# Attention 1 of a two-layer attention and expert kernel: scores made twice, by rows and transposed, from stacked fp32r halves

## The chip, the cores and the metric

The kernel runs on one core of a Trainium2 chip. The metric is the device time of one execution in microseconds, the median of the runs shown. Lower is better.

## The reference

x is 4 batches of 512 tokens with 256 features, ctx has the same shape. Two layers follow each other, and each adds an attention and a mixture of experts to x.

```
x = x + attention0(layernorm(x), ctx)
x = x + experts0(layernorm(x))              # 8 experts, the best 2, hidden 512
x = x + attention1(layernorm(x), ctx)
x = x + experts1(layernorm(x))              # 12 experts, the best 3, hidden 1024

attention1:                                  # 16 heads of 16 features
  q = (layernorm(x) @ Wq + bq) / 2 ; k = (ctx @ Wk + bk) / 2 ; v = ctx @ Wv + bv
  scores = q @ k.T per head, -inf above the diagonal
  out = softmax(scores) @ v, heads side by side, @ Wo + bo
```

## The kernel before

Everything that goes to memory between stages is fp32. In attention 1 a token block is a batch of 512 tokens, that is 4 tiles of 128 (`TB`). Each engine has its own program, ordered by hand and tied to the others by semaphores. The stages in order are attention 0, the routing of layer 0, `experts(0)`, attention 1 with the routing of layer 1 mixed in, and `experts(1)`. The expert stages take blocks of 256 tokens (`BT`) and split every fp32 operand into a high and a low fp32r part, so that three fp32r matmuls stand for one fp32 matmul (`PARTS`, L560 to L600).

Attention 1 goes through the batches in turn: `batch(0)`, a loop over batches 1 and 2, and `batch(3)`.

- **Front.** SyncE loads the experts' results (`gat`, L438) and the batch's ctx (`ctxT`, L328). VectorE adds the results to x (`combine`, L1347). TensorE makes keys (L627), values (L634), the transposes of the normalised x (L465) and queries (L647) in fp32. VectorE spreads the keys into `kz`, one copy per head that is zero outside the head's 16 rows (L1383), so that a score matmul can contract all 128 rows.
- **Per head.** `scores` (L651) makes for each query tile q one fp32 matmul of (q+1)*128 columns (L660), and adds the causal triangle by a bf16 matmul of the identity with a mask (L661). VectorE takes the negated row maxima (L1394), ScalarE the exponentials with the maximum as bias (L925). `turn_probs` transposes the ten 128x128 blocks on TensorE (L675), VectorE and ScalarE copy them out (L1402, L937).
- **Per 4 heads.** `values` multiplies by v, four heads side by side in four column groups of 32 (L685). A column of ones in v gives the row sums. ScalarE copies (L941), TensorE transposes back (L694), VectorE divides (`normalise`, L1404).
- **Border of a batch.** The heads are transposed (L719), projected (L726), added to x with the bias (L1437, L1440), normalised again (L1036 to L1054), gated (L471), and routed: `choose` (L1062) and `places` (L1107) on VectorE, `ranks` (L478) on TensorE. GpSimd scatters the rows (`scatter`, L984 to L992).

The order on TensorE is `scores(h+1)`, then `turn_probs(h)`, then a group's `values` and `turn_out` one head later. Score banks 0 to 2 and turned banks 3 to 5 are single, bank 6 holds the values, bank 7 serves the rest. Square root and exponential alternate on ScalarE, with a table load at each change. The last batch's routing is followed by the block table (`blocks`), and `experts(1)` starts when the rows have been scattered.

## Time and profile before

| | us |
|---|---|
| median of the runs (3 runs) | 1244.38 |
| lowest and highest | 1243.78, 1245.00 |
| the profiled execution's own time | 1246.43 |
| its span | 1244.6 |
| TensorE busy | 1058.4 (85% of the span) |
| VectorE busy | 885.5 (71%) |
| ScalarE busy | 692.1 (56%) |
| GpSimd busy | 268.6 (22%) |
| mean granted TensorE clock | 0.918 of 2.4 GHz |

PE is TensorE's matmul, PEld its weight load, DVE VectorE, ACT ScalarE, POOL GpSimd, SP SyncE. An fp32 matmul shows as two records, an fp32r, a bf16 one or a transpose as one. A record's mean time holds the pipeline's latency, so the cost of one among many is read from the start of a run of them to the start of what follows, its pitch. A busy share is an average over stages with different limits.

### The profile page before, as it was taken

Reading aid. Unit: us, or ns where it says so; the run is one execution under the profiler, and the core shown is the slowest. Engines: PE = TensorE matmul, PEld = TensorE weight load, DVE = VectorE, ACT = ScalarE, POOL = GpSimd, SP = SyncE. Lnnn points to the kernel's source line nnn. Section 1 sums busy time; section 2 is a strip of 40 time slices with the busy share of each in tenths; the row PEclk is TensorE's granted clock in tenths of the full one; section 3 lists DMA queues with packets and bytes.
Section 4 is the critical chain, followed back from the end, with each engine's and each line's share of the span. In section 5 each row is a group of like instructions: output and inputs, shape, how many; then the busy total and the mean of one; then the engine's idle time right before and its main releaser. Section 6 shows DMA issues by size and latency. Waiting matters only on the chain.

```text
span 1244.6 us, 24669 instructions
## 1 busy us (share of the span) xinstructions
PE 1058.4 (85%) x7470; PEld 883.2 (71%) x7470; DVE 885.5 (71%) x2173; ACT 692.1 (56%) x1314; POOL 268.6 (22%) x200
## 2 busy tenths in 40 slices
PE   4959419999958998998998993379999999999995
PEld 2545318999825665665666662279999999999995
DVE  2373739999856757657656755278889889889883
ACT  0525218888716645654664651256766767667672
POOL 0013041323300002101200301203334333233333
PEclk9866659999979999999999996589999999999998
DMA  6001077777440001001100101758787788888873
GB/s 211 25 14 57 4 232 220 239 233 228 146 177 1 1 13 53 23 1 45 42 0 17 53 1 46 243 178 236 222 244 227 226 241 235 233 224 228 242 195 69
DMA packets 122607, 165.63 MB, mean 133 GB/s; under 512 B 14593, under 2 KB 96642, under 8 KB 122562
## 3 DMA queue, kind: packets, MB, share of 16 engines
q1 hardware_dynamic: 102930, 134.25, 34.9%
q0 software_dynamic: 16128, 26.03, 8.8%
q10 hardware_dynamic: 3504, 4.80, 1.1%
q8 instruction: 22, 0.36, 0.1%
q14 instruction: 23, 0.19, 0.0%
HBM read 130.72 MB, written 34.32 MB: 133 GB/s over the span
## 4 chain that ended last, share of the span: by engine, by line
PE 63%; DVE 14%; issue 9%; DMA 7%; ACT 3%; POOL 3%; DVEq 1%; SPq 1%; POOLq 0%; ACTq 0%
PE bank L596 15%; PE bank L583 15%; PE bank L660 10%; PE bank L675 5%; PE bank L685 3%; DMA token_y<-ysb,desti 3%; POOL sorted_x L991 2%; DVE wup L1254 2%; PE bank L523 2%; PE bank L465 2%; PE bank L627 1%; PE bank L569 1%; DVE wdn L1260 1%; PE bank L726 1%; PE bank L504 1%
## 5 line engine op out<-in xcount | busy, mean ns | idle before, releaser
L583 PE MATMUL bank<-xT,wup 128*128 128x256 f32 x2232 | 282.7, 287 | 8.0 <-DVE xT L1265 8.0
L596 PE MATMUL bank<-wdn,hid 128*128 128x256 f32 x2232 | 283.3, 286 | 0.8 <-issue 0.8
L583 PEld LDWEIGHTS bank<-xT,wup 128*128 128x128 f32 x2232 | 277.1, 196 | 9.3 <-DVE xT L1265 4.0
L596 PEld LDWEIGHTS bank<-wdn,hid 128*128 128x128 f32 x2232 | 273.0, 193 | 1.1 <-issue 1.1
L1008 POOL DMA_INDIRECT out<-ysb,desti x70 | 140.9, 2012 | 310.5 <-ACT ysb L857 271.7
L991 POOL DMA_INDIRECT sorted_x<-xn,sloti x80 | 77.7, 972 | 536.0 <-DVE sloti L1129 513.4
L660 PE MATMUL bank<-regA,qT 128*128 128x512 f32 (+3 forms) x512 | 179.3, 473 | 8.1 <-ACT p L925 4.2
L842 ACT ACTIVATE hraw<-bank,bup 128x256 f32<-128x256 f32 x280 | 117.0, 474 | 117.7 <-PE bank L583 117.6
L1394 DVE TENSOR_REDUCE negmax<-bank 128x1 f32<-128x512 f32 (+3 forms) x256 | 117.3, 487 | 76.9 <-PE bank L661 73.7
L925 ACT ACTIVATE p<-bank,negmax 128x512 f32<-128x512 f32 (+3 forms) x256 | 120.5, 525 | 84.2 <-DVE negmax L1394 83.8
L1272 DVE TENSOR_TENSOR hid<-hraw,hid 128x512 fp32r<-128x512 f32 x186 | 128.8, 693 | 6.4
L817 ACT ACTIVATE wup<-wraw_up 128x1024 fp32r<-128x1024 f32 (+1 forms) x116 | 96.3, 882 | 52.6 <-DMA wraw_up<-in_up 52.6
L660 PEld LDWEIGHTS bank<-regA,qT 128*128 128x128 f32 x512 | 79.2, 195 | 61.6 <-issue 39.6
L1260 DVE TENSOR_TENSOR wdn<-wraw_down,wdn 128x1024 fp32r<-128x1024 f32 (+1 forms) x116 | 114.9, 1007 | 3.1 <-ACT wdn L824 2.6
L1254 DVE TENSOR_TENSOR wup<-wraw_up,wup 128x1024 fp32r<-128x1024 f32 (+1 forms) x116 | 112.2, 1008 | 2.8 <-ACT wup L817 2.8
L824 ACT ACTIVATE wdn<-wraw_down 128x1024 fp32r<-128x1024 f32 (+1 forms) x116 | 100.4, 886 | 2.3 <-DMA wraw_down<-in_L_ffn_Wdown 2.3
L569 PE MATMUL bank<-con,xsc 128*128 128x128 f32 x232 | 37.5, 286 | 68.6 <-DVE xsc L1295 36.6
L675 PE MATMUL bank<-con,p 128*128 128x128 f32 x640 | 82.0, 274 | 10.1 <-DVE pT L1402 7.1
L1271 DVE CAST hid<-hraw 128x512 fp32r<-128x512 f32 x186 | 79.9, 429 | 5.1 <-ACT hraw L842 2.9
L569 PEld LDWEIGHTS bank<-con,xsc 128*128 128x128 f32 x232 | 26.6, 145 | 73.2 <-DVE xsc L1295 41.0
L675 PEld LDWEIGHTS bank<-con,p 128*128 128x128 f32 x640 | 68.8, 141 | 13.5 <-issue 7.8
L1010 POOL DMA_INDIRECT token_y<-ysb,desti x46 | 49.8, 1082 | 123.4 <-DVE desti L1281 106.5
(186 smaller groups left out, 1172.6 us busy)
## 6 DMA issues: line engine op xcount, KB each, us to landing
wraw_up<-in_up SPq DMA_DIRECT2D x35, 1024.0 KB, 5.0
wraw_down<-in_L_ffn_Wdown SPq DMA_DIRECT2D x35, 1024.0 KB, 5.6
xsc<-sorted_x SPq DMA_DIRECT2D x58, 264.0 KB, 2.9
wraw_up<-in_up SPq DMA_DIRECT2D x23, 512.0 KB, 4.1
wraw_down<-in_dn SPq DMA_DIRECT2D x23, 512.0 KB, 4.4
bdn<-in_L_ffn_bdown SPq DMA_DIRECT2D x35, 128.0 KB, 4.7
ctxT<-in_ctxT SPq DMA_DIRECT2D x8, 512.0 KB, 4.4
gat<-token_y SPq DMA_DIRECT2D x4, 1024.0 KB, 9.6
```

The source lines that it names most:

```text
L583: last = pe.matmul(bank[1 + ch][:, m * BT:(m + 1) * BT], wup[par][:, w, c * L["H"] + h * P:c * L["H"] + (h + 1) * P], xT[par][:, v, c * BT ...
L596: last = pe.matmul(bank[5 + par][:, t * D:(t + 1) * D], hid[par][:, v, h * BT + t * P:h * BT + (t + 1) * P], wdn[par][:, w, h * D:(h + 1) ...
L660: pe.matmul(bank[part][:, at:at + w], qT1[:, c, q * P:(q + 1) * P], kz[:, h, 0:w], start=True, stop=False)
L675: last = pe.transpose(bank[3 + min(k, 2)][:, at + (q - k) * P:at + (q - k + 1) * P], src, ident)
L842: last = act.activation(hraw[ch % 2][:, m * BT:(m + 1) * BT], bank[1 + ch][:, m * BT:(m + 1) * BT], ACT.Gelu, bias=bup[par][:, h:h + 1])
L925: last = act.activation(p1[:, h % 2, QOFF[q]:QOFF[q] + w], bank[part][:, at:at + w], ACT.Exp, bias=negmax[:, h % 2, q:q + 1])
L991: pool.indirect_dma_start(sorted_x, bass.IndirectOffsetOnAxis(sloti[:, k, t:t + 1].bitcast(U32), 0), xn[:, t, :], None).then_inc(R["scatte ...
L1008: pool.indirect_dma_start(out, to, ys, None, compute_op=ALU.add).then_inc(M["y_stored"], 16)
L1254: dve.tensor_tensor(wup[par][:, 1, cols], raw(i, 0, par)[:, cols], wup[par][:, 0, cols].bitcast(F32), ALU.subtract).then_inc(M["up_ready"], 1)
L1260: dve.tensor_tensor(wdn[par][:, 1, cols], raw(i, 1, par)[:, cols], wdn[par][:, 0, cols].bitcast(F32), ALU.subtract).then_inc(M["down_ready ...
L1272: dve.tensor_tensor(hid[par][:, 1, cols], hraw[ch % 2][:, :], hid[par][:, 0, cols].bitcast(F32), ALU.subtract).then_inc(M["h_ready"], 1)
L1394: last = dve.tensor_reduce(negmax[:, h % 2, q:q + 1], bank[part][:, at:at + w], AX.X, ALU.max, negate=True)
```

## The change

Attention 1 is replaced on all five engines (`attention1()` on each), and written out without loops. Attention 0 and both expert stages keep their matmuls, and get buffers and semaphores of their own or shared in another way.

- **Stacked operands.** Queries and keys are split into high and low fp32r parts (`shi`, `slo`). SyncE writes them to `qk_rows` in HBM and reads them back by 12 DMAs per half batch of 8 heads (`stack`), so that each head has 48 rows: keys high, low, high over queries high, high, low. Two heads (a pair) sit at partitions 0 and 64. One fp32r matmul over 48 rows gives the head's score. `kz` is gone.
- **Scores by rows** (`scores`), for the maxima alone: 8 fp32r matmuls and 8 bf16 masks per pair. Each maxima instruction of VectorE covers both heads.
- **Scores transposed** (`scores_turned`), 5 pairs later (`LAG`): 50 rows, with two rows of ones under the keys and the negated maxima, high and low, under the queries. The maxima get there by a transpose per half batch and 4 DMAs (`stack_maxima`). 8 fp32r matmuls and 8 bf16 masks per pair, with the mask as weights. ScalarE's exponential of this goes straight to `pT`; the probabilities' transposes and their copies are gone.
- **Values** are multiplied as before. Everything else on TensorE goes through one bank, `spare`, one job at a time; a job waits until the one before has been read (`Spare`).
- **Moved.** The inverse standard deviation is made on GpSimd by a power (`rstd`), the biases of v and the output are folded and added to x on GpSimd (`add_bias`), normalised rows are transposed straight from `xn`. The projection and routing of a batch run among the pairs of the batch two later. Fronts run among the pairs of the batch before. Both first ctx loads are issued ahead of the four `gat` loads.

The core of the diff (the whole of it is some 1,170 lines):

```diff
+            spair = [scope.enter_context(nc.psum_tensor(f"spair{i}", [P, 2, 512], F32)) for i in range(2)]
+            sT = [scope.enter_context(nc.psum_tensor(f"sT{i}", [P, 512], F32)) for i in range(2)]
+            oacc = scope.enter_context(nc.psum_tensor("oacc", [P, 512], F32))
+            spare = scope.enter_context(nc.psum_tensor("spare", [P, 512], F32))
...
+            def write_rows(op, b):
+                split, written = ((q_split, q_written), (k_split, k_written))[op]
+                if b:
+                    sp.wait_ge(stack_odd, 192 * b)
+                sp.wait_ge(split, 2 * b + 2)
+                for hl, t in enumerate((shi, slo)):
+                    sp.dma_start(qk_rows[op, hl].rearrange("(c p) k -> p c k", p=P), t[:, :, :].bitcast(F32)).then_inc(written, 16)
+            def stack(half):
+                b = half // 2
+                sp.wait_ge(q_written, 32 * b + 32)
+                sp.wait_ge(k_written, 32 * b + 32)
+                if half >= 3:
+                    sp.wait_ge(sT_psum, 6 * (4 * (half - 3) + 4))
+                for dst, op, parts in ((kst, 1, (0, 1, 0)), (qst, 0, (0, 0, 1))):
+                    for row, hl in enumerate(parts):
+                        rows = qk_rows[op, hl, half % 2 * P:(half % 2 + 1) * P, :].rearrange("(r a d) k -> a d r k", a=2, d=DH)
+                        for a in range(2):
+                            at = a * 64 + row * DH
+                            sp.dma_start(dst[at:at + DH, half % 3, :, :].bitcast(F32), rows[a]).then_inc((stack_even, stack_odd)[half % 2], 16)
...
+                def scores(n, part):
+                    half, r = n // 4, n % 4
+                    if n % 4 == 0 and part == 0:
+                        pe.wait_ge((stack_even, stack_odd)[half % 2], 192 * (half // 2 + 1))
+                    k = 3 * n + part
+                    if k >= 2:
+                        pe.wait_ge(s_taken, k - 1)
+                    unit = spair[k % 2]
+                    tiles = ((3, 0),) if part == 0 else ((2, 0),) if part == 1 else ((1, 0), (0, 256))
+                    for q, at in tiles:
+                        for a in range(2):
+                            rows = slice(a * 64, a * 64 + KROWS)
+                            pe.matmul(unit[:, a, at:at + (q + 1) * P], qst[rows, half % 3, r, q * P:(q + 1) * P],
+                                      kst[rows, half % 3, r, 0:(q + 1) * P], start=(at == 0), stop=False)
+                    for q, at in tiles:
+                        for a in range(2):
+                            last = pe.matmul(unit[:, a, at + q * P:at + (q + 1) * P], ident_b[:, :], causal_b[:, :], start=False,
+                                             stop=(q == tiles[-1][0]))
+                    last.then_inc(s_psum, 1)
+                def scores_turned(m, part):
+                    half, r = m // 4, m % 4
+                    if m % 4 == 0 and part == 0:
+                        pe.wait_ge((nm_even, nm_odd)[half % 2], 64 * (half // 2 + 1))
+                        pe.wait_ge(ones_in, 64)
+                    for a in range(2):
+                        e = 2 * (3 * m + part) + a
+                        if e >= 2:
+                            pe.wait_ge(probs1, e - 1)
+                        rows = slice(a * 64, a * 64 + KROWS + 2)
+                        for k, at in ((part, 0),) if part < 2 else ((2, 0), (3, 256)):
+                            last = pe.matmul(sT[a][:, at:at + S - k * P], kst[rows, half % 3, r, k * P:(k + 1) * P],
+                                             qst[rows, half % 3, r, k * P:S], start=(at == 0), stop=False)
+                        for k, at in ((part, 0),) if part < 2 else ((2, 0), (3, 256)):
+                            last = pe.matmul(sT[a][:, at:at + P], causal_b[:, :], ident_b[:, :], start=False, stop=(part < 2 or k == 3))
+                        last.then_inc(sT_psum, 1)
...
+                for n in range(PAIRS + 2 * NPAIR - 2):
+                    s, b, m = n % NPAIR, n // NPAIR, n - LAG
+                    for part in range(3):
+                        if n < PAIRS:
+                            scores(n, part)
+                        if 0 <= m < PAIRS:
+                            scores_turned(m, part)
+                        if part == 0 and s in (0, 4) and 4 <= n <= PAIRS:
+                            turn_maxima(n // 4 - 1)
+                        if part == (1 if s in (0, 4) else 0) and n % 2 == 0 and 8 <= n <= PAIRS + 6:
+                            turn_out(n // 2 - 4)
+                        if s == 0 and part == 2 and 2 <= b:
+                            project(b - 2, 0)
+                            project(b - 2, 1)
+                        if s == 1 and part < 2 and b + 1 < B:
+                            turn_x(0, b + 1, part)
+                        if s == 2 and part > 0 and 2 <= b:
+                            turn_x(1, b - 2, part - 1)
+                        if s == 3 and part < 2 and b + 1 < B:
+                            queries(b + 1, part)
+                        if s == 3 and part == 2 and 2 <= b:
+                            gate1(b - 2)
+                        if s == 4 and part == 2 and b + 1 < B:
+                            keys_of(b + 1, 0)
+                        if s == 5 and part == 0 and b + 1 < B:
+                            keys_of(b + 1, 1)
+                        if s == 5 and part == 1 and 2 <= b:
+                            ranks1(b - 2)
+                        if s == 6 and part > 0 and b < B:
+                            values_of(b, part - 1)
+                        if s == 7 and part < 2 and 1 <= b <= B:
+                            turn_heads(b - 1, part)
+                    if n % 2 and 7 <= n <= PAIRS + 5:
+                        values((n - 7) // 2)
...
+                def exps(m, part):
+                    j = m // 2
+                    if m % 2 == 0 and part == 0 and j >= 2:
+                        act.wait_ge(o_psum, j - 1)
+                    w = (512, 384, 384)[part]
+                    for a in range(2):
+                        act.wait_ge(sT_psum, 2 * (3 * m + part) + a + 1)
+                        act.activation(pT[:, j % 2, m % 2 * 2 + a, POFF[part]:POFF[part] + w], sT[a][:, 0:w], ACT.Exp).then_inc(probs1, 1)
...
+                def maxima(n, part):
+                    k = 3 * n + part
+                    half, r = n // 4, n % 4
+                    dve.wait_ge(s_psum, k + 1)
+                    for q, at in ((3, 0),) if part == 0 else ((2, 0),) if part == 1 else ((1, 0), (0, 256)):
+                        last = dve.tensor_reduce(nm[:, half % 2, :, r, q], spair[k % 2][:, :, at:at + (q + 1) * P], AX.X, ALU.max, negate=True)
+                    last.then_inc(s_taken, 1)
```

## Rows read from the trace of the kernel before

**Rows 1.** Windows by stage: window, its us, busy us by engine, PEclk, DMA share, GB/s
```profile
349.00:371.00 22.00, 14.74 (x40) 7.95 (x40) 14.97 (x44) 4.13 (x7) 0.00 (x0) 0.73 0.63 227
...
466.20:565.60 99.40, 92.80 (x590) 60.99 (x590) 64.53 (x184) 56.91 (x118) 11.77 (x12) 0.98 0.08 28
...
749.80:772.10 22.30, 9.60 (x45) 8.25 (x45) 12.23 (x58) 4.22 (x6) 0.00 (x0) 0.66 0.00 0
```

**Rows 2.** Waits in the third batch, 565.6 to 664.8 us: total, times, longest
```profile
ACT p L925 <- DVE negmax L1394: 21.2, 25, 3.3
DVE negmax L1394 <- PE bank L661: 17.4, 24, 3.2
```

**Rows 3.** TensorE's largest groups in the third batch
```profile
L660 PE MATMUL bank<-regA,qT 128*128 128x512 f32 (+3 forms) x128 | 45.0, 474 | 1.0 <-ACT qT L907 0.9
L675 PE MATMUL bank<-con,p 128*128 128x128 f32 x160 | 20.5, 274 | 3.3 <-DVE pT L1402 2.5 <-ACT p L925 0.8
```

**Rows 4.** Timeline, one head of batch 0: start, us, what
```profile
408.05 1.02 PE L660 MATMUL bank<-regA,qT 128*128 128x512 f32 x2
...
408.91 0.22 PE L661 MATMUL bank<-causal_b,ident_b 128*128 128x128 bf16 x1
...
408.97 0.86 PE L660 MATMUL bank<-regA,qT 128*128 128x384 f32 x2
...
411.70 1.02 PE L660 MATMUL bank<-regA,qT 128*128 128x512 f32 x2
```

**Rows 5.** Timeline of TensorE in experts(1), up matmuls of one block
```profile
903.62 5.92 PE L583 MATMUL bank<-xT,wup 128*128 128x256 f32 x48
```

**Rows 6.** Timeline, into the column groups of the values and out
```profile
431.76 1.26 PE L675 MATMUL bank<-con,p 128*128 128x128 f32 x10
...
432.95 2.36 PE L685 MATMUL bank<-pT,v 128*32 128x512 f32 x32
...
435.24 1.13 PE L660 MATMUL bank<-regA,qT 128*128 128x512 f32 x2
```

**Rows 7.** Groups by form in the third batch, VectorE and ScalarE
```profile
L937 ACT ACTIVATE pT<-bank 128x384 f32<-128x384 f32 x32 | 14.0, 499 | 0.6 <-PE bank L675 0.6
...
L1394 DVE TENSOR_REDUCE negmax<-bank 128x1 f32<-128x512 f32 x16 | 11.0, 689 | 12.8 <-PE bank L661 12.8
L925 ACT ACTIVATE p<-bank,negmax 128x512 f32<-128x512 f32 x16 | 11.0, 687 | 16.8 <-DVE negmax L1394 16.6
...
L1394 DVE TENSOR_REDUCE negmax<-bank 128x1 f32<-128x384 f32 x16 | 8.9, 555 | 1.5 <-PE bank L661 0.7
```

**Rows 8.** Timeline of the front of batch 0
```profile
352.90 3.27 DVE L1356 TENSOR_TENSOR x<-x,gat 128x256 f32<-128x256 f32 x8 [12.61 <-DMA gat<-token_y]
...
366.54 3.70 PE L647 MATMUL bank<-xnT,wq 128*128 128x512 f32 x8 [0.74 <-ACT xnT L766]
...
371.02 1.13 PE L660 MATMUL bank<-regA,qT 128*128 128x512 f32 x2 [0.78 <-ACT qT L907]
```

**Rows 9.** DMA issues: engine, op, count, KB each, median us to landing
```profile
gat<-token_y SPq DMA_DIRECT2D x4, 1024.0 KB, 9.6
...
out<-x SPq DMA_DIRECT2D x4, 512.0 KB, 3.2
```

**Rows 10.** Timeline of SyncE, one issue at the start
```profile
12.20 0.47 SPq L339 DMA_DIRECT2D bq<-in_bq1T  x1
```

**Rows 11.** Timeline of the tail: values, gate, slots of the last batch
```profile
743.42 2.36 PE L685 MATMUL bank<-pT,v 128*32 128x512 f32 x32 [0.74 <-issue]
...
762.61 3.59 PE L471 MATMUL bank<-gw,xnT 128*128 128x12 f32 x16 [0.69 <-ACT xnT L766]
...
772.02 0.17 DVE L1129 CAST sloti<-slotf 128x12 int32<-128x12 f32 x1
```

**Rows 12.** Timeline of TensorE at the first pair of heads, after an idle of 4.00 us
```profile
377.84 1.96 PE L660 MATMUL bank<-regA,qT 128*128 128x512 f32 x2 [4.00 <-ACT p L925]
```

**Rows 13.** Window of the matmuls that follow that idle, columns as in Rows 1
```profile
377.80:381.10 3.30, 3.26 (x6) 1.29 (x7) 0.69 (x1) 1.36 (x4) 0.00 (x0) 0.52 0.00 0
```

More of the change, by code:

```diff
@@ L1429, in batch @@
-                normalise(3)
-                if not last_one:
-                    dve.wait_ge(k1_ready, 2 * b + 4)
-                    front_keys(range(HG))
-                    front_values(b + 1)
-                for q in range(TB):
-                    if q % 2 == 0:
-                        dve.wait_ge(attn1, 2 * b + (q // 2 + 1))
-                    last = dve.tensor_tensor(tile(q), bank[7 if q // 2 else 5][:, (q % 2) * D:(q % 2 + 1) * D], tile(q), ALU.add)
-                chn.link(last)
@@ new lines, in attention1 @@
+                dve.wait_ge(bias_psum, 1)
+                dve.tensor_tensor(bo1[:, :], spare[:, 0:D], bo1[:, :], ALU.add).then_inc(bias_ready, 1)
+                dve.memset(nmx[:, 64:P].bitcast(F32), 0.0)
+                combine(0, range(1))
+                stats_of(0, 0)
+                for c in range(KC):
+                    low(0, c, k_high, bk1, k_split)
+                norm_x(0, 0)
+                combine(0, range(1, 2))
+                for c in range(KC):
+                    low(0, c, q_high, bq1, q_split)
```

746 lines of the change are left out of this document (408 added, 338 removed).

## The prediction

> **What bounds the kernel now.** I read the windows by stage first [rows 1]. Attention 1 with its front and its tail runs from 349.0 to 772.1 us, 423 of the span's 1244.6. In a full batch TensorE is busy 92.8 us of 99.4, VectorE 64.5, ScalarE 56.9, at a granted clock of 0.98. So TensorE bounds the stage, and the waits say that the two others wait for it or for each other [rows 2]: none of them holds TensorE up for long. Its two largest groups are the fp32 scores, 45.0 us of a batch, and the transposes of the probabilities, 20.5 [rows 3]. The timeline gives one head 3.65 us (408.05 to 411.70): 2.55 for four scores with masks, 1.10 for ten transposes [rows 4]. A pair costs 7.3 us, eight pairs 58.4, so 99.4 - 58.4 = 41 us of a batch are values, fronts, borders and their handshakes. The front costs 22.0 us and the tail behind the projection 22.3, the latter with VectorE busy 12.2 and TensorE 9.6, that is latency. The two expert stages aren't touched and stay as they are.
>
> **TensorE's work for a pair after the change.** An fp32 score of 512 columns takes 0.86 us up to its mask [rows 4], four passes of 0.215. A 256-column fp32r matmul with its weights takes 5.92/48 = 0.12 us [rows 5], one pass. So a head's four fp32r scores cost 0.215 + 0.16 + 0.12 + 0.12 = 0.61 us (384 columns in proportion; no row has 128 columns in fp32r: at least a quarter of that, at most the 0.215 of a fourfold pass, and I take 0.12 because its weight load is as long).
> - By rows: two heads, 1.23 us one after the other, 0.61 side by side. The nearest row for side by side is the values, where 16 products with together 5120 columns of four passes end in 2.36 us [rows 6], so the column groups do run in parallel. Weight loads of 128 columns may not. I take 0.8.
> - Transposed: the mask stands between the heads, so they can't overlap: 1.23.
> - 16 masks at the 0.06 us from mask to next score [rows 4]: 0.96.
> - Switches. The scores use half the array's rows, the masks the whole. Each part of a pair goes half, whole, half, whole, half, whole: 6 switches, 18 per pair. The trace has switches only around the values: the last transpose starts at 431.76 + 1.26 - 0.27 = 432.75, the first value product at 432.95, 0.20 where the transposes' pitch is 0.11; on the way out it is 0.20 again, and the first score behind lasts 1.13 instead of 1.02 [rows 4, 6]. A switch thus costs 0.09, or 0.20 with the exposed weight load. Below, it could be nothing between row groups. I take 0.12, nearer to the first because scores have a second head's work behind them: 2.2 us.
> The sum is 5.2 us for a pair that cost 7.3.
>
> The Trainium skill, page "TensorEngine Tiling (Array Packing)", section "Tiling Modes", says "Mode switching requires drain". By that rule a switch waits for the whole pipeline and has a price of its own below. The 0.20 around the values agrees with some drain, not with a free switch.
>
> **A batch.** 8 pairs 41.6 us. Values 4 x 2.36 = 9.4, as now. Keys, values of ctx, queries and projection are as much fp32 as now, 3.6 each by the queries' 3.70 [rows 8]: 14.4. Transposes, 40 at 0.11: 4.4. Gate and ranks 2.5. All these pass through the bank `spare`, and TensorE stands behind each until ScalarE or VectorE has read it: some 20 jobs, most with scores between, 0.25 us each on average: 5. Together 77.3 us, against 99.4. TensorE still bounds it: VectorE's maxima take 0.69 - 0.56 = 0.134 us per 128 columns [rows 7], so 2.7 + 4 x 0.09 = 3.0 us a pair, 24 a batch, and 20 more for norms, splits, routing; only the first pair of a batch has it longer than TensorE (10.6 to some 9, and later pairs give that back). ScalarE's exponentials cost per pair 2 x (0.54 + 0.44 + 0.44) = 2.8 us by the copy's 0.50 for 384 columns, 3.4 by the 0.69 with bias [rows 7], some 35 us a batch with copies. The table loads are gone, but weren't TensorE's wait.
>
> **What the new path adds.** The front: `gat` is issued behind two ctx loads, 1 MB that at 227 GB/s [rows 1] delays the first 1 MB of results by 4.5 us (it landed before 352.9, [rows 8]). Then combine 3.3, statistics 2.0, the low keys 1.4, normalise 1.4, transposes and queries through one bank 10, which makes 379 where the split queries are done. Then 2 writes to HBM, 0.5 + 3.2 by a store of 512 KB [rows 9], 12 stack loads at 0.47 [rows 10] and 3 to land: 393. First scores were at 371.0 [rows 8]: +22. Behind it `combine` of the other batches is covered.
> - Pairs 0 to 4 have no transposed side: VectorE sets 3 to 6.5 us each, 22, and pair 5 waits 2 for its maxima's DMAs: 24.
> - Pairs 5 to 31: 24.4 for the rest of batch 0, 70.5 for batch 1 (no projection or gate yet), 77.3 for batch 2, 69.2 for batch 3 (no next front): 241.4.
> - Pairs 32 to 36 have the transposed side only, 3.2 us each plus jobs: 30. Last values 2.4.
> - Each later stack has a chain of 13 us on SyncE's queue against 2.7 slots of 9 us: hidden. So is a half batch's transfer of maxima, some 6 us against one slot; without that cover it costs 2 us, 8 times.
> 393 + 24 + 241.4 + 30 + 2.4 = 690.8. Before, the last values end at 745.8 and the slots are ready at 772.0, 26.2 later [rows 11]. The new tail has bias and square root's table loads gone, but two handshaken projections and transposes more through `spare`, and two GpSimd operations, of which no row exists: from nothing to 1.3 each (its spacing of scatter issues), 1.5 together: 31. GpSimd's 12 scatters of batch 2, 15 us, start with this tail and just fit ahead of its `rstd`. Slots are ready at 722 instead of 772.
>
> GpSimd's `add_bias` is asked for two batches later, so I count nothing. The Trainium skill, "GPSIMD Engine Reference", section "Elementwise — side-by-side cycle accounting", has 4.5 us for an add of 2048 fp32 columns; its 1024 would be 2.2 by that estimate, and the sum wouldn't change.
>
> **Sum.** -50 us. The profiled execution took 1246.43 around a span of 1244.6, the runs' median is 1244.38; the difference is taken off the median: 1194.
>
> **Rivals.**
> - **Cheap switches** (0 to 0.03) and heads fully side by side: a pair costs 3.0. 27 pairs save 2.2 more, 59, but then jobs, VectorE's first pairs and the maxima's DMAs come out from cover and give 10 to 15 back: 1148. For: the two row groups write separate banks and wait for nothing. Against: the 0.20.
> - **Dear switches**, 0.20 each: 18 x 0.08 = 1.4 per pair over 27, and half of it over 5: +43, 1237, hardly faster. For: it is what the values show in both directions.
> - **Full drain, slower.** Place: every part of every pair, in `scores` and most in `scores_turned`, where both heads are single. Price: a transpose lasts 0.27 and has a pitch of 0.11, so a drain is 0.16, and an fp32r weight load of 0.12 behind it isn't hidden: 0.28 per switch, 2.9 more per pair, 27 x 2.9 + 5 x 1.4 = 85: 1279. It decides from 0.12 + 50/516 = 0.22 us per switch (27 x 18 + 5 x 6 of them, rounded to 516).
> - **Lower clock, slower too.** After an idle of 4.00 us the first score takes 1.96 instead of 1.02 us [rows 4, 12], and the granted clock there is 0.52, the lower level of 1.2 GHz [rows 13]. The new order has small waits, not one of 4 us, in pairs; but if a pair in three ran at 1.2 GHz, at some 5 us each, the 50 us would be gone: 1245 and above.
> - **The DMA path is late** at each batch and each half batch, by 5 and 2 us: 3 x 5 + 8 x 2: 1225. For: 13 DMAs in a row on one queue. Against: 2.7 slots of cover.
> - **It doesn't do what it says**: TensorE's order forbids overlap in `scores` too, heads one after the other: +0.43 x 32 = 14, 1208, inside the forecast's own width.
>
> **How the numbers follow.** Forecast (1170 to 1222) 0.45, cheap switches 0.25, dear ones 0.10, late DMAs 0.07, full drain 0.08, clock 0.05. A change within 0.2% (2.5 us, about what a measurement of this kernel can tell from none) takes 0.02 from the dear switches' end. Faster 0.85, same 0.02, slower 0.13. The range takes in cheap and dear switches, 1140 to 1240, and leaves out the drain.
>
> **What would show it.** Right: the first row score near 393; full batches of 77 us; TensorE's start to start at a mask or a turned score 0.1 above its columns; TensorE busiest, VectorE some 45 us a batch; slots ready near 722; expert stages unchanged. Wrong: turned scores that start 0.25 or more behind the mask (drain); a clock below 0.9 in the pairs; TensorE's waits led by `stack` or `qst` DMAs; or a batch near 60 us, with TensorE waiting for `spare`'s readers and for VectorE.

## The result, and the profile after

The changed kernel takes 1233.1 us against 1243.8 for the kernel before, measured side by side; the ratio is 0.9905, with a 95% interval of 0.9882 to 0.9928. So it is faster, clear of the noise but by under 1%: 11 us where 50 were forecast. The changed kernel's executions range from 1224.3 to 1258.9 us, those of the kernel before from 1240.9 to 1246.2. The profiled execution of the changed kernel took 1227.1 around a span of 1225.2, six less than the median.

The stretches of attention 1, measured against the forecast's own times (us; the n-th pair starts with its first row score):

| stretch | forecast | measured | short by |
|---|---|---|---|
| first row scores at | 393 | 400.33 | 7.3 |
| pairs 0 to 4 | 24 | 28.95 | 5.0 |
| pairs 5 to 7 | 24.4 | 27.7 | 3.3 |
| batch 1 | 70.5 | 71.15 | 0.7 |
| batch 2 | 77.3 | 76.4 | -0.9 |
| batch 3 | 69.2 | 77.2 | 8.0 |
| pairs 32 to 36 | 30 | 38.9 | 8.9 |
| last values | 2.4 | 4.5 | 2.1 |
| from there to the slots | 31 | 33.2 | 2.2 |
| slots ready at | 722 | 758.34 | 36 |

Before, the slots were ready at 772.0 [rows 11]. Of the 36 us, 5.7 come back behind them: 466.9 us from the slots to the end against 472.6 before, in stages that the change does not touch. No experiment looked at those.

The windows of the changed kernel, columns as in [rows 1]:

```profile
400.30:431.00 30.70, 23.50 (x105) 11.66 (x105) 20.45 (x38) 3.53 (x6) 3.62 (x3) 0.71 0.43 79
431.00:461.00 30.00, 29.97 (x165) 16.82 (x165) 14.41 (x27) 14.08 (x27) 0.02 (x1) 0.89 0.56 106
461.00:540.00 79.00, 78.06 (x489) 42.74 (x488) 39.68 (x73) 34.89 (x67) 4.88 (x5) 0.94 0.46 84
540.00:620.00 80.00, 78.14 (x513) 44.25 (x513) 45.90 (x109) 36.97 (x71) 16.52 (x17) 0.97 0.49 99
620.00:690.00 70.00, 69.05 (x433) 39.92 (x432) 30.64 (x77) 28.87 (x57) 11.66 (x12) 0.83 0.15 39
690.00:725.00 35.00, 34.11 (x200) 18.13 (x198) 10.20 (x52) 14.79 (x29) 3.19 (x4) 0.71 0.06 19
725.00:758.40 33.40, 16.04 (x61) 11.76 (x57) 10.20 (x51) 3.20 (x6) 11.02 (x13) 0.60 0.17 60
```

Read the first number behind the window's length beside the third from the end. From 620 to 725 TensorE is busy 103 of 105 us, and yet its granted clock is 0.83 and then 0.71; in a full batch before it was 0.98 [rows 1]. The two stretches that lie there are the two that fall short the most, by 8 and 9. From 461 to 620 the clock is 0.94 and 0.97, and the batches cost what was forecast. TensorE hardly waits for anybody.

One pair at the full clock (start, us, what), from TensorE's timeline:

```profile
490.12 0.50 PE L656 MATMUL spair<-kst,qst 48*128 48x512 f32 x2
490.56 0.28 PE L660 MATMUL spair<-causal_b,ident_b 128*128 128x128 bf16 x2
490.77 0.50 PE L675 MATMUL sT<-qst,kst 50*128 50x512 f32 x1
491.20 0.23 PE L678 MATMUL sT<-ident_b,causal_b 128*128 128x128 bf16 x1
491.36 0.50 PE L675 MATMUL sT<-qst,kst 50*128 50x512 f32 x1
491.79 0.23 PE L678 MATMUL sT<-ident_b,causal_b 128*128 128x128 bf16 x1
491.86 0.28 PE L730 MATMUL spare<-con,nmx 128*128 128x128 f32 x1
492.07 0.44 PE L656 MATMUL spair<-kst,qst 48*128 48x384 f32 x2
```

Read the starts, not the lengths. The first row part runs from 490.12 to 490.77, 0.65; the first turned part from there to 491.86, 1.09. The pair's two other parts, not shown, take 0.58 and 0.98, 0.71 and 1.08: 5.09 us for the pair, forecast 5.2. Jobs of the batch's border between the parts are not counted. A turned product and its mask take 0.59 here (490.77 to 491.36). The same products at the low clock (0.50, that is 1.2 GHz, from 705.09 to 707.70 and in the last values), later in the same execution:

```profile
705.09 0.69 PE L675 MATMUL sT<-qst,kst 50*128 50x384 f32 x1
705.71 0.29 PE L678 MATMUL sT<-ident_b,causal_b 128*128 128x128 bf16 x1
705.93 0.69 PE L675 MATMUL sT<-qst,kst 50*128 50x256 f32 x2
...
720.61 4.50 PE L688 MATMUL oacc<-pT,v 128*32 128x512 f32 x32 [0.42 <-ACT pT L1043]
```

384 columns with their mask take 0.84 (0.53 at 676.06, at the full clock), and the last values 4.50 instead of 2.36 [rows 11]. Between the first three lines stands no wait.

The front of the changed kernel in the timeline (SyncE's issues and TensorE's products):

```profile
377.55 3.38 PE L705 MATMUL spare<-xqT,wq 128*128 128x512 f32 x4 [1.78 <-DVE slo L1612]
...
382.53 0.36 SPq L489 DMA_DIRECT2D qk_rows<-shi  x1
382.93 0.47 SPq L489 DMA_DIRECT2D qk_rows<-slo  x1
386.68 2.67 SPq L503 DMA_DIRECT2D kst<-qk_rows  x6
389.40 2.77 SPq L503 DMA_DIRECT2D qst<-qk_rows  x6
392.27 2.71 SPq L503 DMA_DIRECT2D kst<-qk_rows  x6
395.35 2.64 SPq L503 DMA_DIRECT2D qst<-qk_rows  x6
...
400.33 0.80 PE L656 MATMUL spair<-kst,qst 48*128 48x512 f32 x2 [19.40 <-DMA qst<-qk_rows]
```

Two rows of its DMA issues from 370 to 404 us: line, queue, count, KB each, median us from issue to landing.

```profile
kst<-qk_rows SPq DMA_DIRECT2D x12, 128.0 KB, 7.3
qst<-qk_rows SPq DMA_DIRECT2D x12, 128.0 KB, 10.2
```

The split queries are done at 382.5 instead of 379, and 17.8 us pass from there to the first row scores instead of 14. The write (4.2 us) and the twelve issues (5.5) are near their terms. It is the loads that land late, 8.2 us behind the first half's last issue, not 3. From 388 to 400 us the DMA engines are busy all the time and move 143 GB/s; in the two writes of 512 KB before, they moved 370 and more.

### The profile page after: what moved, and what is told of

Same layout as the page of the kernel before. It is cut to its first block, busy times and chain, and to the rows that moved or that the text cites. A ratio compares the mean times of both kernels' runs of the same rounds, so it can differ in the third digit from the quotient of the medians.

```text
span 1225.2 us, 22964 instructions
## 1 busy us (share of the span) xinstructions
PE 1022.7 (83%) x7098; PEld 823.7 (67%) x7098; DVE 807.0 (66%) x1892; ACT 606.0 (49%) x1114; POOL 290.0 (24%) x227
## 4 chain that ended last, share of the span: by engine, by line
PE 67%; DVE 10%; issue 8%; DMA 7%; POOL 3%; ACT 2%; SPq 1%; DVEq 1%; POOLq 0%; ACTq 0%
PE bank L856 17%; PE bank L869 16%; PE sT L675 6%; PE oacc L688 4%; DMA token_y<-ysb,desti 3%; PE spair L656 3%; PE sT L678 3%; PE spair L660 2%; PE spare L705 2%; DVE wup L1456 2%; PE bank L610 2%; PE spare L755 2%; PE bank L842 1%; PE spare L722 1%; PE bank L552 1%
## 5 line engine op out<-in xcount | busy, mean ns | idle before, releaser
L1156 POOL DMA_INDIRECT out<-ysb,desti x70 | 138.2, 1975 | 307.2 <-ACT ysb L998 268.5
L1571 DVE TENSOR_REDUCE nm<-spair 128x2 f32<-128x1024 f32 (+3 forms) x128 | 101.6, 820 | 90.4 <-PE spair L660 90.1
L1043 ACT ACTIVATE pT<-sT 128x384 f32<-128x384 f32 (+1 forms) x192 | 99.8, 526 | 86.4 <-PE sT L678 82.2
L675 PE MATMUL sT<-qst,kst 50*128 50x128 f32 (+3 forms) x256 | 92.2, 402 | 1.5 <-DMA qst<-nmT 1.0
L1191 POOL DMA_INDIRECT sorted_x<-xn,sloti x48 | 46.6, 971 | 137.3 <-DVE sloti L1332 123.9
L1158 POOL DMA_INDIRECT token_y<-ysb,desti x46 | 49.3, 1072 | 123.4 <-DVE desti L1483 106.4
L656 PE MATMUL spair<-kst,qst 48*128 48x512 f32 (+3 forms) x256 | 48.2, 416 | 22.7 <-DMA qst<-qk_rows 19.4
L969 ACT ACTIVATE xT<-bank 128x512 fp32r<-128x512 f32 x58 | 34.8, 599 | 54.2 <-PE bank L842 51.7
L675 PEld LDWEIGHTS sT<-qst,kst 50*128 50x128 f32 x256 | 45.0, 196 | 21.5 <-issue 3.7
```

The costliest lines, as they stand in the source:

```text
L675: last = pe.matmul(sT[a][:, at:at + S - k * P], kst[rows, half % 3, r, k * P:(k + 1) * P], qst[rows, half % 3, r, k * P:S], start=(at == 0 ...
L1043: act.activation(pT[:, j % 2, m % 2 * 2 + a, POFF[part]:POFF[part] + w], sT[a][:, 0:w], ACT.Exp).then_inc(probs1, 1)
L1156: pool.indirect_dma_start(out, to, ys, None, compute_op=ALU.add).then_inc(M["y_stored"], 16)
L1571: last = dve.tensor_reduce(nm[:, half % 2, :, r, q], spair[k % 2][:, :, at:at + (q + 1) * P], AX.X, ALU.max, negate=True)
```

## The experiments

Theories: **the clock** (the pairs cost what was forecast, the granted clock does not hold), **the switches** (half to whole array and back cost more than 0.12 each), **the front** (its DMAs and VectorE set the start).

### The order of products and masks

**Rows one head after the other.** In `scores`, each head's mask directly behind its products:
```
-  for q, at in tiles: for a in range(2): product(a, q)
-  for q, at in tiles: for a in range(2): mask(a, q)
+  for a in range(2):
+      for q, at in tiles: product(a, q)
+      for q, at in tiles: mask(a, q)
```


> Theory A (a switch between half and whole array costs some 0.15 us and the steady pairs are priced by them): in the scores by rows each head gets its mask before the other's scores, as the transposed side has it. A part of the rows side then costs what a part of the transposed side costs in the changed kernel's trace, 1.18 us instead of 0.65, so 1.5 us more per pair, over 27 pairs bound by TensorE: +41 us, ratio to the kernel before near 1.023. Theory B (only the granted clock took the gain, switches are nearly free): the same columns and weights at the same clock, only the overlap of two heads is lost, 0.5 us per pair: +14 us, ratio near 1.002.

Measured: ratio 1.0666 (1.0614 to 1.0717), far beyond both. Six switches more per pair are 6 x 0.12 x 32 = 23 us. Together with the lost overlap they can be priced by the next version, whose turned side saves six switches and gains an overlap: 1.48 us a pair at the full clock, 47 us. The medians lie 95 us apart (1328.3 against 1233.1). Two of its windows show the rest:

```profile
461.00:540.00 79.00, 79.00 (x337) 40.80 (x338) 27.32 (x51) 25.16 (x48) 3.62 (x3) 0.67 0.21 42
540.00:620.00 80.00, 79.05 (x345) 42.51 (x343) 31.43 (x60) 24.29 (x46) 4.86 (x5) 0.71 0.38 67
```

TensorE is idle for 1 of these 159 us and runs at 0.67 and 0.71. So an order has two prices, its own and that of the clock it gets.

**Turned products of both heads together**, then both masks: 12 switches for 18.
```
+  for k, at in ks:
+      for a in range(2): product(a, k)
+  for a in range(2):
+      for k, at in ks: mask(a, k)
-  for a in range(2): products(a); masks(a)
```


> In the transposed scores both heads' products come first and both masks behind them: 12 switches per pair instead of 18, and the heads can overlap. Theory A: the transposed side falls from 3.4 us a pair to the 1.95 of the rows side, 1.5 us over 32 pairs, 40 to 47 us less than the changed kernel: ratio near 0.955. Theory B: the overlap alone, 0.5 us per pair, 15 us: 0.98. If the clock hangs on how densely the array is fed, the granted clock of the last five pairs rises too.

**Two switches per part.** The masks of both sides behind the products of both sides, 6 per pair.
```
+  both = [scores(n, part), scores_turned(m, part)]   # each stops once, ahead of its masks
+  for g in both: next(g)          # products of both sides
+  for g in both: next(g, None)    # masks of both sides
```


> As the one before, and the masks of both sides stand behind the products of both sides: 6 switches per pair. Theory A: another 6 x 0.15 = 0.9 us per pair, 25 to 29 us less than with 12 switches, if VectorE (maxima 3.0 us a pair and 20 us of other work a batch) doesn't take over: ratio near 0.935. Theory B: within 0.3% of the run with 12 switches.

Measured: 0.9657 (0.9621 to 0.9692) and 0.9658 (0.9626 to 0.9691). The first part of a pair at the full clock, with 12 switches a pair:

```profile
492.66 0.50 PE L656 MATMUL spair<-kst,qst 48*128 48x512 f32 x2
493.10 0.28 PE L660 MATMUL spair<-causal_b,ident_b 128*128 128x128 bf16 x2
493.31 0.49 PE L676 MATMUL sT<-qst,kst 50*128 50x512 f32 x2
493.74 0.29 PE L680 MATMUL sT<-ident_b,causal_b 128*128 128x128 bf16 x2
493.86 0.28 PE L732 MATMUL spare<-con,nmx 128*128 128x128 f32 x1
```

The turned part takes 0.55 (493.31 to 493.86) where it took 1.09. All three parts together take 3.61 us without their waits, against 5.09: 1.48 less, theory A's 1.5, and 47 us over 32 pairs. Of that the median shows 29. From 461 to 690 us TensorE is idle for 23.5 us, where it was for 3.8. The second run, with 6 switches, gains nothing on the first: there TensorE is idle for 35.0. TensorE's largest wait from 420 to 680 us (total, times, longest) is the same in both. With 12 switches a pair:

```profile
PE sT L676 <- ACT pT L1045: 9.7, 20, 1.2
```

And with 6:

```profile
PE sT L677 <- ACT pT L1052: 17.4, 32, 1.2
```

With one bank per head for turned scores, TensorE now waits for ScalarE's exponentials. Theory A had the pair right and left out this wait. For the second run theory B's number came true, although the switches do cost time: their gain went into idle time, a good part of it this wait. How the rest of it divides is open.

**Without the masks** (the triangle stays unmasked, so that part of the computation is left out):
```
-  mask(a, q)      # in scores and in scores_turned
```


> The changed kernel without the 16 bf16 mask products of a pair; the triangle above the diagonal is left in the scores, so this part of the computation is left out. By the forecast's prices masks (0.96 us) and switches between half and whole array (2.2 us) go, 3.2 of a pair's 5.4 us; VectorE's maxima (3.0 us a pair) and ScalarE's exponentials (near 3.2 us) become the bound of a pair. Theory A (switches and masks are priced right and the clock falls because of the alternation): a batch of eight pairs falls from 77 to 56 to 60 us, 70 to 85 us in all, the clock above 0.9: ratio 0.92 to 0.935. Theory B (the half-array products themselves bring the lower clock): the clock in the batches stays at or falls below 0.85 and the ratio is 0.94 to 0.96.

Measured: 0.9522 (0.9494 to 0.9549). In its timeline, a pair's first parts at the full clock:

```profile
483.57 0.50 PE L656 MATMUL spair<-kst,qst 48*128 48x512 f32 x2
483.91 0.40 PE L671 MATMUL sT<-qst,kst 50*128 50x512 f32 x2
484.24 0.33 PE L724 MATMUL spare<-con,nmx 128*128 128x128 f32 x1
```

0.34 and 0.33 us for two products of 512 columns each, where one after the other the columns alone take 2 x 0.215: the two heads run side by side in their row groups, at least in part. With masks these two parts took 0.65 + 1.09 = 1.74. What a switch costs in it is read below, from a version that has the masks and no switch. The clock is lower than with the masks (windows of the same kernel):

```profile
461.00:540.00 79.00, 67.77 (x406) 36.95 (x404) 47.28 (x89) 37.28 (x78) 7.24 (x6) 0.82 0.57 101
540.00:620.00 80.00, 68.21 (x424) 37.63 (x427) 47.05 (x124) 37.06 (x77) 12.94 (x14) 0.86 0.44 94
```

That is theory B's side: taking the masks away does not give the clock back, and a part of what they cost is lost to it. TensorE has idle time here, which the changed kernel has not, so this run alone doesn't tell idle time from half-array products.

### What brings the clock down

**Whole-array products in the front and the first pairs**, 38 of float32 and 512 columns into free banks:
```
+  fill(6); keys_of(0, c); fill(...)      # around keys, behind queries
+  if n < 3: fill(1, part % 2)            # behind each part of pairs 0 to 2
```


> Adds 38 fp32 products of 512 columns into unused banks while TensorE waits in the front (6 ahead of the keys, 7 behind them, 16 behind the queries) and in pairs 0 to 2 (one a part). No result changes. Clock theory: the keys' and queries' pairs of products take 1.9 us instead of 3.75, the ramp's scores 0.44 instead of 0.73, so the first row scores come 4 to 6 us earlier and the ramp is 5 us shorter: 8 to 11 us less than the changed kernel, ratio near 0.983. Rival (the front is bound by the DMAs and by the engines' turns on one bank, not by the clock): no gain, or some us lost to products that the wait doesn't hide.

Measured: 0.9938 (0.9914 to 0.9962), no gain in the total. The first row scores came at 399.1 and pair 5 at 430.2 (400.3 and 429.3 in the changed kernel). But the front's start differs: `combine` began at 358.4 here and at 355.6 there, both times when the results had landed. From `combine` to the write of the split queries 22.5 us passed instead of 26.9, at a clock of 0.91 instead of 0.56; in ten of the eleven executions that have the changed kernel's front it was 26.8 to 27.3, and in the eleventh (whole-array score products, below), where the queries' second product ran at the full clock by itself, 25.1. So 4.4 us of the front go with the clock, the clock theory's 4 to 6. In the first pairs the clock was 0.89 without a gain, but the products that raised it kept TensorE busy for 28.0 of 31 us (23.5 before), so they say nothing about what the clock costs there. Behind them it fell all the same, to 0.72 from 431 to 461.

**One small whole-array product in every part:**
```
   unit = spair[k % 2]
+  pe.matmul(unit[:, 0, 0:128], ident, con[:, 0:128], start=True, stop=True)
```


> The changed kernel with one float32 product more, whole array, 128 columns, ahead of each part's row scores (into the same unit, overwritten by the part's first products), and in the last five pairs ahead of each part's turned scores: 111 products, some 0.2 us each at the full clock, so 20 to 24 us of TensorE work added. Theory A (what the changed kernel lost against the forecast is mostly the granted clock, which falls while TensorE alternates between half-array products and masks): with these products between, the mean granted clock from the first row scores to the last values rises from 0.71 to 0.97 by stretch to 0.95 or more in all of them, and the time is the changed kernel's or less: ratio to the kernel before 0.98 to 0.992, with a smaller spread. Theory B (the clock does not depend on what stands between, or the loss is elsewhere): the added work is paid in full, ratio 1.006 to 1.012, and the clock stays below 0.85 in the ramp and the last pairs.

**The same with both heads' turned products together.**
```
+  for k, at in ks: for a in range(2): product(a, k)  # as above
+  pe.matmul(unit[:, 0, 0:128], ident, con[:, 0:128], start=True, stop=True)
```


> The same products, put into the order of the kernel whose turned products of both heads go together (ratio 0.966 before). Theory A: the clock rises as above and part of the added 20 to 24 us falls into the 9.7 us in which TensorE waits there for ScalarE's exponentials: ratio 0.955 to 0.965. Theory B: the work is paid and only the waits hide some: ratio 0.973 to 0.985.

**The same in the last five pairs alone**, again on that order.
```
+  if n >= PAIRS and m < PAIRS:
+      pe.matmul(spair[part % 2][:, 0, 0:128], ident, con[:, 0:128], start=True, stop=True)
```


> The kernel whose turned products of both heads go together, with a float32 product of 128 columns (0.2 us) ahead of each part's turned scores in the last five pairs alone, where the changed kernel's clock stood at 0.71: 15 products, 3 us of work if paid. Theory A (the low clock of the last pairs can be lifted there, as it was at 0.95 with such products in every part): the last pairs and last values 4 to 8 us shorter than without them, ratio 0.960 to 0.964 against 0.9657. Theory B (the clock in the last pairs follows from the whole stretch before): no gain or 3 us more, ratio 0.966 to 0.969.

Measured: 0.9977 (0.9944 to 1.0009), 0.9719 (0.9687 to 0.975) and 0.9649 (0.9609 to 0.969). On the changed kernel the clock rose to 0.95 from 690 to 725 and to 0.98 in batch 1, but stayed at 0.72 and 0.77 from 400 to 461; of the 20 to 24 us added, 9 (by the ratios) to 12 (by the medians) were paid. On the better order, the clock was 1.00 from 431 to 620 and the time rose by 2 us (medians) to 8 (ratios), with 4 us of the added work in waits (5.4 for ScalarE instead of 9.7). So such products bought back a part of what they cost, never more, and aren't worth it. In the last pairs alone they can't be told from nothing.

**Whole-array score products:** all products over 128 rows of a constant tile, same columns, count and place. The scores are left out, constants stand in their place.
```
-  matmul(unit[...], qst[rows, ...], kst[rows, ...])     # 48 or 50 rows
+  matmul(unit[...], wide[:, 0:128], wide[:, ...])       # 128 rows
```


> The changed kernel with its fp32r score products over all 128 rows of a constant tile, with the same columns, count and places, in place of 48 or 50 rows of the stacked queries and keys: the scores are left out (constants stand in their place), the masks stay. No switch between half and whole array is left, and two heads' products can't run beside each other. TensorE's part of a pair by columns: 2560 columns on each side, 2.1 us at the full clock, and 16 masks 0.9 us, 3.1 to 3.3 us instead of 5.3. Theory A (the half-array products, alone or alternating with masks, bring the clock down): granted clock 0.95 or more from the first row scores to the last values and a ratio of 0.92 to 0.935. Theory B (the clock falls with anything dense in this stage, or with waits): a clock of 0.8 to 0.88 between, as without the masks, and 0.945 to 0.955.

Measured: 0.9436 (0.9394 to 0.9478). Its windows:

```profile
461.00:540.00 79.00, 73.75 (x585) 50.23 (x584) 47.82 (x88) 40.20 (x83) 5.58 (x6) 1.00 0.54 97
540.00:620.00 80.00, 74.82 (x591) 52.12 (x590) 49.84 (x131) 36.62 (x77) 12.96 (x14) 0.96 0.40 95
620.00:680.00 60.00, 54.44 (x433) 36.40 (x434) 24.08 (x85) 30.29 (x62) 15.96 (x17) 0.94 0.12 42
```

The clock is 1.00, 0.96 and 0.94 (0.77 from 400 to 431, where TensorE waits). It has idle time too, as the version without masks, and a clock of 1.00 and 0.96 where that had 0.82 and 0.86; it has the changed kernel's masks and order, and more idle time than that. What it lacks is the half-array products, and with them the switches. So on the clock theory A holds, but for the first pairs. On the time it does not: the ratio lies just under B's, since a pair's parts cost 0.67 + 0.75, 0.53 + 0.76 and 0.70 + 0.75 = 4.16 us and not 3.3. Against 5.09 that is 0.93 a pair, 30 of the 55 us between the medians; the other 25 come in spite of more waits than in the changed kernel, and fit a clock that holds. Its first part shows what a switch costs:

```profile
480.58 0.73 PE L660 MATMUL spair<-wide 128*128 128x512 f32 x2
481.16 0.28 PE L664 MATMUL spair<-causal_b,ident_b 128*128 128x128 bf16 x2
481.25 0.48 PE L679 MATMUL sT<-wide 128*128 128x512 f32 x1
481.57 0.23 PE L682 MATMUL sT<-ident_b,causal_b 128*128 128x128 bf16 x1
481.61 0.48 PE L679 MATMUL sT<-wide 128*128 128x512 f32 x1
```

From start to start the turned product takes 0.32 and its mask 0.04, where the changed kernel has 0.43 (490.77 to 491.20) and 0.16 (491.20 to 491.36): 0.11 and 0.12 for the two switches. Two row products one after the other take 0.58, where side by side they take 0.34. The rows were not varied by themselves: the values were constants too, so whether the rows in use or what stands in them decides is open.

### The front

**Two queues:** `qst`'s six loads of the first half from ScalarE's queue.
```
-  for dst, op, parts in ((kst, ...), (qst, ...)):        # SyncE, half 0
+  for dst, op, parts in ((kst, ...),):
+  act.wait_ge(q_written, 32); act.dma_start(qst[...], rows[a])   # six of them
```


> The changed kernel with the six stack loads of qst for the first half issued by ScalarE's queue as soon as the split queries are written, beside SP's six of kst. Theory A (the 18.7 us from the split queries to the first row scores are set by the issue of 16 transfers one behind another on SP): the first row scores come 3 to 4 us earlier than 400.3 and the total falls by as much, ratio 0.986 to 0.989. Theory B (the landing of the write and of the loads themselves sets it): within 1 us of 400.3, ratio 0.99.

Measured: ratio 1.0002 (0.9986 to 1.0017); first row scores at 402.9, 20.0 us behind the write's issue instead of 17.8. The `qst` loads were issued 2.7 us sooner, but so were the second half's loads, on the same full DMA engines. So it is not the issue that sets the start. The total is 9 us above the changed kernel's, with a clock of 0.80 from 461 to 540 instead of 0.94. This lower clock in batch 1 is a clean reading of what the clock costs. Batch 1 has the same products of TensorE (454 records) in the changed kernel, here and in the version with the gathered rows first (below), and TensorE has no idle time in any of the three. As windows:

```profile
456.99:528.14 71.15, 71.15 (x454) 37.98 (x450) 34.37 (x61) 33.73 (x64) 3.63 (x3) 0.93 0.43 83
457.69:537.36 79.67, 79.67 (x454) 42.17 (x450) 34.51 (x61) 33.99 (x64) 3.63 (x3) 0.81 0.39 74
```

The first line is the changed kernel: 71.15 us at a clock of 0.93. The second is the gathered rows first: 79.67 at 0.81. With two queues it is 79.52 at 0.81. TensorE's work is the same, and 0.12 of the clock cost 8.5 us.

**The second half held back:**
```
   stack(0)
+  sp.wait_ge(stack_even, 192)
   stack(1)
```


> The changed kernel, where SP waits for the landing of the first half's twelve stack loads before it issues the second half's twelve. In the changed kernel the window in which the loads land shows the DMA engines fully busy at some 135 GB/s; the first half's 1.5 MB alone would take 11.6 us at that rate, from 387 to 398.6. Theory A (the second half's loads, issued from 392.3 on, share that rate with the first half's last ones): the first row scores come at 396 to 398.5 instead of 400.3, and pair 4, the first of the second half, waits for its loads, some 12 us behind, until 409 to 411, when only pair 1 is at work, so nothing is lost: 2 to 4 us less in the total, ratio 0.987 to 0.99. Theory B (the first half's loads alone are bound by their own rate): the first row scores stay within 1 us of 400.3 and the total within noise of the changed kernel's.

Its four times, 1222.8 to 1243.7, are too few and too far apart for a verdict on the total. In its timeline 16.2 us pass from the write's issue (384.34) to the first row scores (400.50), against 17.8 (17.4 to 18.9 in the ten other executions that issue these loads as the changed kernel does): the second half's share is 1 to 2, less than the 2 to 4 of theory A, and the remaining 12.0 from the first load's issue are the loads' own rate.

**Gathered rows first:** the load of batch 0's results ahead of context 0.
```
-  ctx1_load(0); ctx1_load(1)
   for b in range(B):
       sp.dma_start(gat[...], token_y[...])
+      if b < 2: ctx1_load(b)
```


> The changed kernel with SP's issues in the front in another order: batch 0's gather load, then context 0, then batch 1's gather load, then context 1. Theory A (the keys' products and splits that now stand ahead of the queries' chain do not matter, the gathered rows' landing sets the queries): split queries done 1 to 4 us before 382.5 and the first row scores as much before 400.3. Theory B (the keys' two products, their splits on VectorE and the one spare bank set it, as the traces show L713 waiting 8.1 us for VectorE): within 1 us.

Measured: 0.9896 (0.9822 to 0.997), the changed kernel's ratio. The queries' first product started at 372.01, to the digit as without the edit: that is theory B's mechanism. The second took 1.96 instead of 3.38 us, at the full clock, and the first row scores came at 398.5, 1.8 earlier, inside theory A's range. The edit need not have done that: in the whole-array version, whose front is the changed kernel's but for one load of constants, the second product took 1.95 too and the scores came at 398.7. Over all eleven executions with that front they came at 398.7 to 403.6.

**Best version: turned products together, second half held, gathered rows first.**
Its diff is the three shown above.


> The order with both heads' turned products together, with the first half's stack loads landing before the second half's are issued, and the gather load of batch 0 ahead of context 0. Theory A (the two front edits give 1 to 2 us each, and what the front gains stays): ratio 0.961 to 0.965 against 0.9657. Theory B (the clock's state from one execution to the next outweighs it): 0.965 to 0.968, not to be told apart.

Measured: 0.9596 (0.957 to 0.9622), median 1195.6; first row scores at 397.7, 2.6 earlier than in the changed kernel and 4.6 earlier than with the order alone. It beats both kernels. It is also 8.5 us under the order alone, below theory A's range and more than the front accounts for, and the two intervals touch.

## Why the prediction was wrong

The direction, the stage's bound and the pair's sum were right. The step that failed is the clock at which the sum was made: it priced every pair at the full clock, and the rival **lower clock** had a chance of 0.05. Its sign, a clock below 0.9 in the pairs, is what the profile after shows, 0.83 and 0.71 from 620 to 725 us.

- **A pair.** 5.09 us against 5.2, the turned side alone 3.20 (the pair from 681.74 to 685.74, less the jobs between) against 3.2. The term most in doubt, the switch, is 0.11 to 0.12 beside the whole-array version, 0.12 taken. That the sum came so close is in part luck: one after the other, a 512-column product and its mask take 0.36 there, where the forecast has 0.215 + 0.06, and two heads side by side save more than it counted. The rivals drain (0.28), dear (0.20) and cheap switches (up to 0.03) all fall with that. The Trainium skill, page "TensorEngine Tiling (Array Packing)", section "Tiling Modes", says that a mode switch drains, and the trace agrees that a switch costs something, 0.11 to 0.12 us, not that it costs the 0.28 at which the forecast priced a drain.
- **Batches.** 71.15 and 76.4 against 70.5 and 77.3, at clocks of 0.93 and 0.98. Batch 1 came out right by luck. Drawn on from 79.67 us at 0.81 and 71.15 at 0.93, the full clock would give some 66, an estimate; so its work was priced some 4 us too high, and the clock took that back. TensorE bounds the batches, as said; VectorE is busy 45.90 us in the window from 540 to 620, forecast 45 a batch. The later DMAs are covered: TensorE's waits for them come to 1.0 us from 420 to 680, so that rival falls too.
- **The clock.** The rival looked for small waits that would bring it down. There are hardly any: from 620 to 725 TensorE is idle for 1.8 of 105 us. At the full clock its busy 69.05 and 34.11 us would be (1 - 0.83) x 69.05 + (1 - 0.71) x 34.11 = 11.7 + 9.9 = 21.6 us shorter. That is at most: a turned product with its mask takes 0.84 and not twice 0.53 at half the clock. Batch 3, the last pairs and the last values are together 19.0 over the forecast. So the clock is large enough for this stretch, and this stretch is half of the whole shortfall. In batch 3 the executions differ too little in the clock to show its price (77.2 us at 0.85, 78.4 at 0.83 with the second half held), so its share there is an estimate; in batch 1 they differ enough, 71.15 against 79.67 us, and there it is shown. The Trainium skill, page "TensorE: Matmul & The Clock Gate", section "Part 1: The HAM clock gate", ties the clock to how busy the engine has recently been. By the profile's busy time the trace does not agree: TensorE was busy 79.00 of 79 us at 0.67 (rows one head after the other). The measurement decides.
- **From one execution to the next.** Two of the changed kernel have spans of 1222.4 us at a mean clock of 0.875 and 1239.4 at 0.858. The products are 1070 and 1063, and in all 20 executions 1059 to 1072: the time moves as the clock does, 17 us between these two. Before and after, the same product is 1244.6 x 0.918 = 1143 and 1225.2 x 0.870 = 1066. It counts idle time too and is no forecast, but it shows the sign of what happened: the change took far more work away than time.
- **The front: 7.3 us.** The queries are 3.5 later than forecast. The terms named for them behind 352.9 add up to 375.5 and not to the 379 of the forecast. `combine` began at 355.6, earlier than the 357.4 in them; from there to the split queries 26.9 us passed, and 22.5 with the clock raised. So the low clock's 4.4 are more than the whole of the 3.5; the queries' two products alone took 3.75 and 3.38 where one at the full clock took 1.96. The DMA term was mis-sized: 3.7, 5.6 and 3 were named, 14 given to them in all, 17.8 measured. The 3 took twelve loads to land like one; the first half's twelve need 12.0 from the first issue alone, 1.6 more with the second half's behind them.
- **Pairs 0 to 7: 8.3 us.** In pairs 0 to 4 TensorE's waits in the first 31 us name VectorE, as forecast (its maxima 2.5, jobs through `spare` 3.6). The clock has a part in them: these pairs took 29.0 us at 0.70, and 31.2 and 32.2 at 0.62 and 0.61 in two versions whose edits do not touch them (12 and 6 switches a pair). How large that part is in the 5.0 us stays open. Pairs 5 to 7 are TensorE's (busy 26.7 of 27.7 us at 0.88), and (1 - 0.88) x 26.7 = 3.2 us is all of their 3.3.
- **The tail: 33.2 against 31.** The two projections take 3.76 and 3.69 us (730.65 and 735.35) at a clock of 0.52, and 1.95 and 1.97 at the full clock (685.74 and 688.63): 3.5 us, which covers it. GpSimd's two operations of `rstdn` take 0.23 and 1.04, 1.3 together (forecast 1.5). `add_bias` took 2.36 us each and nobody waited for it, near the 2.2 that the forecast estimated from the Trainium skill, page "GPSIMD Engine Reference", section "Elementwise — side-by-side cycle accounting".

Of the 36 us, 19.0 thus go with the clock behind 604 us, 3.5 with it in the front, 3.3 in pairs 5 to 7 and 2.2 in the tail, all but the front's by estimate; 3.8 are the loads. The 5.0 of pairs 0 to 4 are not settled. What the forecast took for given, the turned side's order, was worth 29 us by itself.

The profile shows an execution six us under the median. In the versions with two queues and with the gathered rows first, whose pairs are the same, batch 1 was 8.4 and 8.5 us longer at the lower clock. So the stretches that fell short are not the only ones that can.

## What to carry to other kernels

Packing small products into part of the array saves columns, but price the pairs at both clocks before you trust the saving, and read the granted clock beside the busy share: a TensorE that is busy all the time may run at two thirds. Group products of one array mode together, until the reader of their banks is what TensorE waits for; then more grouping gave nothing here. Whether a second bank would help was not tried. Price many small transfers that run together by the rate of them all, from the row of the DMA engines, not by one transfer's landing.

## What the runs showed of the hardware that was not expected

- A TensorE with hardly any idle time was granted 0.67 to 0.83 in stretches of 70 us and more, with 48- or 50-row fp32r products and bf16 masks. With some idle time, it was granted 0.82 to 0.86 without the masks and 0.94 to 1.00 with 128-row products over constants.
- The order alone changed it: 0.94 and 0.97 against 0.67 and 0.71 in about the same stretch, where only the row side's masks stand elsewhere. With the order as it was it also moved by itself from one execution to another, 0.93 against 0.81 over the same 454 products of batch 1.
- A switch between 64-row groups and the whole array cost 0.11 to 0.12 us at the full clock.
- Two fp32r products of 512 columns in different row groups take 0.34 us together, from the first's start to the next part's. Over 128 rows of a constant, one after the other, they take 0.58.
- Stack loads of 128 KB, each to 16 partitions, kept all DMA engines busy at 143 GB/s; the writes of 512 KB from 128 partitions moved 370 and more.
